# V projected for four heads at a time in a ring of ten key-block slots

**Trace summary.** One profiled execution on the slowest core, in us unless ns is written; L12 is line 12 of the kernel. 1 busy time (PEld: TensorE's weight loads), 2 busy tenths in 40 slices (PEclk: granted clock), 3 DMA queues, 4 the chain that ended last, 5 costly groups with the idle time before them and its releaser, 6 DMA issues.

```text
span 286.4 us, 5266 instructions; the slowest of 8 cores (285.7 to 286.4 us)
## 1 busy us (share of the span) xinstructions
PE 280.3 (98%) x1770; PEld 254.5 (89%) x1770; DVE 217.1 (76%) x447; ACT 186.7 (65%) x363; POOL 186.3 (65%) x155
## 2 busy tenths in 40 slices
PE   7999999999999999999999999999999999999995
PEld 7878988888989898989989898989898999899995
DVE  5778798787868777787868787777868686576874
ACT  1558688677795956667667667676665756584452
POOL 3603869755738196987969696979798786481200
PEclk9999999999999999999999999999999999999999
DMA  7851666748666454545475353447352513300002
GB/s 175 220 165 38 165 136 172 173 107 227 136 183 163 127 129 108 133 103 132 116 192 166 82 143 105 119 126 196 105 129 71 128 45 95 92 2 1 0 2 73
DMA packets 19690, 34.23 MB, mean 120 GB/s; under 512 B 4624, under 2 KB 6672, under 8 KB 19664
## 3 DMA queue, kind: packets, MB, share of 16 engines
q1 hardware_dynamic: 19136, 32.79, 45.3%
q0 software_dynamic: 384, 0.98, 1.4%
q10 hardware_dynamic: 144, 0.13, 0.1%
HBM read 13.70 MB, written 0.52 MB: 50 GB/s over the span
## 4 chain that ended last, share of the span: by engine, by line
PE 85%; DVE 4%; SPq 4%; DMA 2%; ACT 2%; issue 2%; POOL 1%; DVEq 0%; POOLq 0%; ACTq 0%
PE pj L805 38%; PE scores L805 17%; PE z_bank L940 16%; PE scores L971 4%; SPq L432 4%; DMA arena<-probs 2%; PE pj L981 2%; PE z_bank L822 2%; PE pj L816 2%; PE scores L908 1%; PE z_bank L925 1%; DVE probs L749 1%; PE pj L893 1%; ACT k_hi L613 1%; PE scores L835 1%
## 5 line engine op out<-in xcount | busy, mean ns | idle before, releaser
L553 POOL TENSOR_TENSOR probsT_lo<-arena,probsT_hi 128x1024 fp32r<-128x1024 f32 (+3 forms) x60 | 92.4, 1574 | 51.6 <-ACT probsT_hi L646 51.6
L635 ACT ACTIVATE probs<-scores,neg_max 128x256 f32<-128x256 f32 (+3 forms) x60 | 47.8, 796 | 27.6 <-DVE neg_max L740 27.4
L740 DVE CUSTOM_DVE_ANT_0 scores<-scores,hidden_keys 128x256 f32<-128x256 f32 (+1 forms) x64 | 52.6, 824 | 13.2 <-PE scores L805 13.1
L749 DVE STREAM_TRANSPOSE probs<-probs 128x256 f32<-128x256 f32 (+3 forms) x60 | 50.4, 842 | 12.8 <-ACT probs L635 12.6
L646 ACT ACTIVATE probsT_hi<-arena 128x1024 fp32r<-128x1024 f32 (+3 forms) x60 | 42.4, 734 | 0.6 <-DMA arena<-probs 0.5
L621 ACT ACTIVATE v_hi<-pj 128x512 fp32r<-128x512 f32 x32 | 19.1, 598 | 28.7 <-PE pj L805 26.4
L805 PE MATMUL pj<-xT_hi,w_qk_hi 128*128 128x512 f32 x90 | 35.5, 394 | 0.1
L805 PE MATMUL pj<-xT_lo,w_qk_hi 128*128 128x512 f32 x90 | 35.3, 393 | 0.0
L940 PE MATMUL z_bank<-probsT_lo,v_hi 128*128 128x64 f32 (+3 forms) x112 | 35.2, 315 | 0.0
L940 PE MATMUL z_bank<-probsT_hi,v_lo 128*128 128x64 f32 (+3 forms) x112 | 35.2, 314 | 0.0
L805 PE MATMUL scores<-k_hi,q_hi 128*128 128x512 f32 (+1 forms) x96 | 34.8, 362 | 0.4 <-ACT probs L635 0.3
(11 more groups left out here) (124 smaller groups left out, 702.2 us busy)
## 6 DMA issues: line engine op xcount, KB each, us to landing
arena<-probs SPq DMA_DIRECT2D x228, 80.0 KB, 2.1
raw_qkv<-wqkv SPq DMA_DIRECT2D x24, 256.0 KB, 3.5
raw_ff<-w SPq DMA_DIRECT2D x3, 704.0 KB, 6.8
raw_o<-wo SPq DMA_DIRECT2D x8, 256.0 KB, 3.6
raw_ff<-w SPq DMA_DIRECT2D x2, 640.0 KB, 5.8
arena<-xk SPq DMA_DIRECT2D x4, 256.0 KB, 4.5
arena<-probs POOLq DMA_DIRECT2D x12, 80.0 KB, 2.8
stream<-xq SPq DMA_DIRECT2D x1, 512.0 KB, 5.6
```

Of the source, the lines that this page charges most:

```text
L553: gp.tensor_tensor(turned_probs("lo", r), cells_of(turned[h % 2], r), turned_probs("hi", r).bitcast(f32), ALU.subtract).then_inc(pl_done, 1)
L635: sc.activation(cells_of(probs[h % 2][:, :], i), by_cell(src), ACT.Exp, bias=neg_max[:, h, i:i + 1], scale=-1.0, accum_out=row).then_inc(s ...
L740: ve.tensor_tensor_reduce(out=tile, in0=tile, in1=hidden_keys[:, S - keys_of(i):], scale=1.0, scalar=LARGEST, op0=ALU.add, op1=ALU.min, ac ...
L749: ve.transpose(own, own).then_inc(tr_done, 1)
```

**Timings so far.**

| | before |
|---|---|
| time, median of 3 | 288.31 us (288.19 to 288.31) |
| profiled execution, its own time | 288.23 us |
| its span on the slowest core | 286.4 us |
| TensorE matmul busy, instructions | 280.3 us (98%), 1770 |
| VectorE, ScalarE, GpSimd busy | 217.1, 186.7, 186.3 us |
| granted TensorE clock | 1.00 |

**Computes.**

```python
x = x + attn(layernorm(x)); x = x + ffn(layernorm(x))
# attn
k = einsum('ihd,bpd->biph', W_K, x); q = einsum('ihd,bpd->biph', W_Q, x); v = einsum('ihd,bpd->biph', W_V, x)
scores = einsum('biph,biqh->biqp', k, q)                  # masked to p <= q
attn = softmax(masked / sqrt(d_head))
z = einsum('biqp,biph->biqh', attn, v)                    # 16 heads, d_head 128
out = einsum('df,bqf->bqd', W_O, z_flat)
# ffn, h = 704
hidden = sigmoid(x @ quant(w1).T) * (x @ quant(w2).T);  out = hidden @ quant(w3).T
```

**Change tried.** For pairs 2 to 7 most of V is made by a new kind of step, VV: one key block for four heads (two neighbouring pairs) in matmuls of 512 columns, where a V step was two key blocks for two heads in matmuls of 256. Set c holds four key blocks (0 to 3 for even c, 4 to 7 for odd c) of pairs c+2 and c+3. The rest (pairs 0 and 1, the upper half of pairs 2 and 7) stays in V steps. The two buffers of V become a ring of ten slots of one key block by four heads. The V weights of two pairs lie side by side in one tile; their order of arrival changes, and from head 6 on GpSimd splits weights and quantises ahead of the low parts of the turned probabilities. The turned probabilities of the last head lie in xT, and the scratch space of software DMA is given as 8192 bytes. Which steps stand in a head, and in which order, is unchanged: two steps of V or VV.

```diff
+WIDE = NG - 3
+V_SLOTS = 10
+SPLIT_FIRST = 6
+SLOT_ORDER = (4, 5, 0, 1, 2, 3, 6, 7, 8, 9)
+
+
 def v_step(t, i):
 
-    return ((t + 1) // HG, i) if t % HG else (t // HG, HG + i)
+    if t < 3:
+        return ("V", 1, HG * (t - 1) + i)
+    if t == 3:
+        return ("V", 2, HG + i)
+    if t < 4 + 2 * WIDE:
+        return ("VV", (t - 4) // 2, HG * (t % 2) + i)
+    return ("V", NG - 1, HG + i)
+
+
+def v_maker(pair, kb):
+
+    if pair < 2 or (pair == 2 and kb >= KB // 2) or (pair == NG - 1 and kb >= KB // 2):
+        return ("V", pair, kb // 2)
+    return ("VV", pair - 2 if (pair - 2) % 2 == kb // (KB // 2) else pair - 3, kb % (KB // 2))
+
+
+def v_slot(pair, kb):
+
+    kind, c, u = v_maker(pair, kb)
+    if kind == "VV":
+        return SLOT_ORDER[(KB // 2 * c + u) % V_SLOTS], pair % 2
+    if kb >= KB // 2 and pair in (0, NG - 1):
+        return 4 + (kb - KB // 2) // 2, kb % 2
+    return kb + (2 if kb >= KB // 2 else 0), pair % 2
+
+
+def v_last_reader(kind, c, u):
+
+    if kind == "VV":
+        return 2 * c + 1 + 2 * (u // 2)
+    return 2 * WIDE + 1 if c == NG - 1 else None
 
 
 def w_step(t, i):
 
-    if t % HG == 0:
-        return ("qk_0", t // HG + 1) if i == 0 else ("o", t // HG)
-    return ("qk_1", (t + 1) // HG) if i == 0 else ("v", (t + 3) // HG)
+    if i == 0:
+        return (f"qk_{t % HG}", (t + 1) // HG if t % HG else t // HG + 1)
+    if t < 5:
+        return [("o", 0), ("v", 2), ("o", 1), ("v", 3), ("o", 2)][t]
+    if t == LAST - 1:
+        return "o", NG - 1
+    return ("v", t // HG + 1) if t % HG == 0 else ("o", (t - 1) // HG if t > 5 else NG)
...
-QUANT_SLOT = {4 + FF_FROM + n: (n // 3, n % 3) for n in range(9)}
+QUANT_SLOT = {5 + FF_FROM + n: (n // 3, n % 3) for n in range(9)}
...
-        w_v = {(k, n): sb(f"w_v_{k}_{n}", [P, DT, GW], f32r) for k in range(2) for n in HL}
+        w_v = {n: sb(f"w_v_{n}", [P, DT, 2 * GW], f32r) for n in HL}
-        v = {(b, n): sb(f"v_{b}_{n}", [P, KB, GW], f32r) for b in range(2) for n in HL}
+        v = {n: sb(f"v_{n}", [P, V_SLOTS, 2 * GW], f32r) for n in HL}
-        lastT = {n: v[0, n][:, :, :].rearrange("p a b -> p (a b)").rearrange("p (n q) -> p n q", q=Q) for n in HL}
+        lastT = {n: xT[n][:, :, :].rearrange("p a b -> p (a b)").rearrange("p (n q) -> p n q", q=Q) for n in HL}
...
+        def w_v_of(n, g):
+            return w_v[n][:, :, g % 2 * GW:(g % 2 + 1) * GW]
+
+        def v_heads(n, h, kb):
+            slot, at = v_slot(h // HG, kb)
+            at = at * GW + h % HG * DH
+            return v[n][:, slot, at:at + DH]
+
+        def v_made(n, kind, c, u):
+
+            if kind == "VV":
+                slot = SLOT_ORDER[(KB // 2 * c + u) % V_SLOTS]
+                return v[n][:, slot, :].rearrange("p (a b) -> p a b", b=GW)
+            (slot, at), (other, _) = v_slot(c, 2 * u), v_slot(c, 2 * u + 1)
+            if slot == other:
+                return v[n][:, slot, :].rearrange("p (a b) -> p a b", b=GW)
+            return v[n][:, slot:slot + 2, at * GW:(at + 1) * GW]
...
+                if t >= SPLIT_FIRST:
+                    for i in range(2 * (t < LAST)):
+                        if w_step(t, i) in W_AT:
+                            split(w_step(t, i))
+                    if t in QUANT_SLOT:
+                        quantise(*QUANT_SLOT[t])
                 for n in range(QT * (t > 0)):
                     turned_lo(t - 1, n)
...
-                        act.wait_ge(av_done, AV_AT["AV", HG * (h - 2) + 1, QT - 1] + 1)
+                elif kind in ("V", "VV"):
+                    if v_last_reader(kind, h, i) is not None:
+
+                        act.wait_ge(av_done, AV_AT["AV", v_last_reader(kind, h, i), QT - 1] + 1)
...
+                elif kind == "VV":
+                    kb = KB // 2 * (h % 2) + i
+                    pj_free(pe, kind, h, i)
+                    if i == 0:
+                        pe.wait_ge(w_split, W_AT["v", h + 3] + 1)
+                    product(pj_bank(kind, h, i)[:, :],
+                            [(lambda n, t=t: xT[n][:, t, kb * P:(kb + 1) * P], lambda n, t=t: w_v[n][:, t, :])
+                             for t in range(DT)]).then_inc(pj_done, 1)
...
-                        pj_ready(pe, pj_out, "V", h // HG, r)
+                        pj_ready(pe, pj_out, *v_maker(h // HG, 2 * r + 1))
...
-    nc = bacc.Bacc("TRN2", target_bir_lowering=False, num_devices=1)
+    nc = bacc.Bacc("TRN2", target_bir_lowering=False, num_devices=1, dynamic_dma_scratch_size=8192)
```

More of the change, by code:

```diff
@@ L158, in all_steps @@
             if kind == "V":
-                step = (kind, *v_step(t + at, i))
+                step = v_step(t + at, i)
             else:
@@ L189 @@
 DVE_STEPS = all_steps(DVE_BEFORE, DVE_HEAD, DVE_AFTER, LIMITS)
-PJ = [s for s in PE_STEPS if s[0] in ("V", "QK", "O", "T")]
+PJ = [s for s in PE_STEPS if s[0] in ("V", "VV", "QK", "O", "T")]
 PJ_AT = {s: n for n, s in enumerate(PJ)}
 AV_AT = {s: n for n, s in enumerate(s for s in PE_STEPS if s[0] == "AV")}
-HI_AT = {s: n for n, s in enumerate(s for s in ACT_STEPS if s[0] in ("V", "QK", "T"))}
+HI_AT = {s: n for n, s in enumerate(s for s in ACT_STEPS if s[0] in ("V", "VV", "QK", "T"))}
 Z_AT = {s: n for n, s in enumerate(s for s in ACT_STEPS if s[0] == "AE")}
-assert PJ == [s for s in DVE_STEPS if s[0] in ("V", "QK", "O", "T")]
-assert list(HI_AT) == [s for s in PJ if s[0] in ("V", "QK", "T")]
+assert PJ == [s for s in DVE_STEPS if s[0] in ("V", "VV", "QK", "O", "T")]
+assert list(HI_AT) == [s for s in PJ if s[0] in ("V", "VV", "QK", "T")]
 assert list(Z_AT) == [s for s in DVE_STEPS if s[0] == "AE"]
@@ L371, in flat4 @@
             return t[:, :, :, :].rearrange("p a b c -> p (a b c)")
-        def w_raw(part):
-            return raw_o[:, :] if part == "o" else raw_qkv[:, {"qk_0": slice(0, QKW), "qk_1": slice(QKW, 2 * QKW),
-                                                              "v": slice(2 * QKW, 2 * QKW + VW)}[part]]
+        def w_v_of(n, g):
[12 more added lines that the diff above has]
+            return v[n][:, slot:slot + 2, at * GW:(at + 1) * GW]
+        def w_raw(part):
+            if part == "o":
+                return raw_o[:, :]
+            if part == "v":
+                return raw_qkv[:, 2 * QKW:2 * QKW + VW].rearrange("p (t c) -> p t c", t=DT)
+            return raw_qkv[:, 0:QKW] if part == "qk_0" else raw_qkv[:, QKW:2 * QKW]
         def w_place(part, g, n):
             if part == "v":
-                return flat(w_v[g % 2, n])
+                return w_v_of(n, g)
             if part == "o":
@@ L573, in _ @@
                             move(pool, t, a, c)
-                if t < LAST:
+                if t < SPLIT_FIRST:
                     for i in range(2):
@@ L581, in _ @@
                         gp.memset(raw_ff[:, i * FP + F:(i + 1) * FP], 0.0).then_inc(ff_pad, 1)
-                if t in QUANT_SLOT:
-                    quantise(*QUANT_SLOT[t])
             for n in range(XN, XN + HALVES):
@@ L599, in _ @@
                         if part == "v" and g >= 2:
-                            pj_ready(act, pj_done, "V", g - 2, HG * 2 - 1)
+                            pj_ready(act, pj_done, "V" if g < 4 else "VV", g - 2 if g < 4 else g - 4, KB // 2 - 1)
                         if part == "o" and g >= 2:
@@ L614, in _ @@
                                   scale=-SCALE if i == 1 else 1.0).then_inc(pj_hi, 1)
-                elif kind == "V":
-                    if h >= 2:
-                        act.wait_ge(av_done, AV_AT["AV", HG * (h - 2) + 1, QT - 1] + 1)
+                elif kind in ("V", "VV"):
+                    if v_last_reader(kind, h, i) is not None:
+                        act.wait_ge(av_done, AV_AT["AV", v_last_reader(kind, h, i), QT - 1] + 1)
                     pj_ready(act, pj_done, kind, h, i)
-                    dst = v[h % 2, "hi"][:, 2 * i:2 * i + 2, :].rearrange("p a b -> p (a b)")
-                    sc.activation(dst, pj_bank(kind, h, i)[:, :], ACT.Copy).then_inc(pj_hi, 1)
+                    sc.activation(v_made("hi", kind, h, i), pj_bank(kind, h, i)[:, :].rearrange("p (a b) -> p a b", b=GW),
+                                  ACT.Copy).then_inc(pj_hi, 1)
                 elif kind == "S":
@@ L648, in _ @@
                     cols = turned_columns(i)
-                    if i == 0:
-                        act.wait_ge(av_done, AV_AT["AV", 13, QT - 1] + 1)
                     if i >= PT_RING:
@@ L728, in _ @@
                     lo_part(qk_part("lo", i), pj_bank(kind, h, i)[:, :], qk_part("hi", i), pj_out, -SCALE if i == 1 else None)
-                elif kind == "V":
+                elif kind in ("V", "VV"):
                     dve.wait_ge(pj_hi, HI_AT[kind, h, i] + 1)
-                    hi, lo = (v[h % 2, n][:, 2 * i:2 * i + 2, :].rearrange("p a b -> p (a b)") for n in HL)
-                    lo_part(lo, pj_bank(kind, h, i)[:, :], hi, pj_out)
+                    lo_part(v_made("lo", kind, h, i), pj_bank(kind, h, i)[:, :].rearrange("p (a b) -> p a b", b=GW),
```

(18 more changed lines are left out.)

**Estimate beforehand.** TensorE was taken to bound the kernel, so only its own time and new waits counted: 288.3 less 1.1 for wide V steps plus 1.3 for two AV waits gives 288.5 us, range 287.5 to 289.7.

**Effect.** The kernel now needs 4.5% more time.

| | before | after |
|---|---|---|
| time, median | 288.31 us | 301.73 us |
| ratio to before | | 1.0449 (1.0425 to 1.0474) |
| profiled execution, its own time and span | 288.23, 286.4 us | 301.52, 299.7 us |
| TensorE matmul busy, instructions | 280.3 us, 1770 | 285.0 us, 1650 |
| mean granted TensorE clock, slowest core | 1.00 | 0.983 |

The kernel became 13.4 us slower. The after page's 40 slices show where: PE has two holes (the digits 3 and 6 inside the row), each with a lower clock in or behind it.

A forecast was written before the change was run, and what follows sets the result against it.

The forecast's parts named there:

- Wide V steps save 0.055 us each, 1.1 us in all.: TensorE's V steps: the same columns in 512-column matmuls save about 0.055 us a step, 1.1 us over 20 steps.
- The low part of V, made in the last step of the head before, holds AV for 0.65 us in two heads.: First AV of a head, key block 7 of pairs 3 and 5: TensorE idles 0.65 us for VectorE, 1.3 us in all.
- The V weights come about 2 us ahead of their use.: GpSimd's splits for pairs 4 to 7: two end at 154.6 at the earliest, V step at 156.65; no wait expected.
- The other moved waits have more slack than that.: All remaining moved waits: claimed more slack than the about 2 us of the V weights, so no cost counted.
- The strongest way to a slower kernel, 290.5 us by late V weights.: Late high parts on ScalarE delay GpSimd's splits; TensorE waits another 0.5 us in each of four heads; slower overall: 0.25.
- The clock at full speed throughout.: TensorE's matmuls where the change acts: taken to run without a gap at the full granted clock; no clock loss counted.

**Why the prediction was wrong.**

The prediction said 288.5 us, range 287.5 to 289.7; measured were 301.73 us, against 288.31 before. Main cause: the change shifts by one head the table that says in which head the feed-forward weights are quantised (turned ternary, on GpSimd). On GpSimd this moves nothing, since the quantising was at the same time written ahead of the low parts of the turned probabilities. But SyncE issues the loads of those weights by the same table, and two of them now stand behind the 16 moves (the DMAs that turn the probabilities of a head) instead of ahead of them: the first was issued at 155.27 us, not at 143.63. GpSimd stands 6.9 and 6.0 us for the two landings in heads 9 and 12, the low parts behind them come late, AV (the product of probabilities and V) waits for those, and TensorE loses 6.2 us in head 10 and 5.9 us in head 13. Two runs show it. The kernel before, with nothing of V changed and only these loads behind the moves, took 298.1 us, 9.8 us more. The changed kernel, with only these loads put ahead of the moves again, took 289.3 us: 12.4 of the 13.4 us came back.

- *Wide V steps save 0.055 us each, 1.1 us in all.* Right. A head with two such steps took 15.42 us instead of 15.54, 0.12 us less for two steps, 1.2 us over ten heads.
- *The low part of V, made in the last step of the head before, holds AV for 0.65 us in two heads.* Right in mechanism and size: AV started 0.64 us late in heads 8 and 12. With early loads and the upper key blocks of V made from block 7 down as well, these heads fell from 16.1 to 15.5 us and the kernel from 289.3 to 288.0 us.
- *The V weights come about 2 us ahead of their use.* Right that no wait on them is in the changed kernel's trace, but the slack was smaller: in head 8 they were ready at 140.00 and wanted at 141.51, 1.5 us, and with AV on time 0.9 us (139.90 and 140.75). GpSimd had first waited 1.2 us for a high part from ScalarE. With the quantising put ahead of the next head's splits, TensorE waited three times for the V weights, 6.7 us in total, and the kernel took 299.2 us.
- *"The other moved waits have more slack than that."* This is the step that failed, and it was put down without a row. One moved wait was GpSimd's wait for the landing of the next feed-forward weights. Before, their load was issued at 143.63 and wanted at 154.53, 10.9 us later, where such a load took at most 7.1 us to land: a slack of 3.8 us or more. After, it was issued at 155.27, wanted at 156.1 and there at 163.0: 6.9 us too late. That GpSimd quantises ahead of the low parts is new in the program text only; it ran them in the same order before.
- *The strongest way to a slower kernel, 290.5 us by late V weights.* Not what happened; the cost came by another buffer of the same engine, and was six times the price named.
- *The clock at full speed throughout.* It wasn't. In head 10 TensorE stood 3.8 and 1.1 us (170.07 and 171.83, less the ends of the matmuls before), 4.9 of the 6.3 us by which that head exceeds its neighbours; about 1.4 us are the stretch behind, at a granted clock down to 0.50, where matmuls of 512 columns were 0.43 us apart instead of 0.23. The Trainium skill, "TensorE: Matmul & The Clock Gate", section "What's actually happening", has two levels, 1.2 and 2.4 GHz, set by how busy the engine was; the trace agrees with those two levels.

The 3.6 us between the 9.8 us of the load's place and the full 13.4 are small terms; the heads 4 to 14 hold 2.4 of them, the rest lies before and behind. The two waits for V and the wide steps nearly cancel. Head 10 is 0.6 us longer than in the run of the kernel before with late loads: there the load took 7.0 us from its issue to GpSimd's start on it, in the changed kernel 7.8. Head 13 is 1.1 us longer: AV started almost as late (3.16 and 3.28 us into the head), but the clock stayed low for longer, 0.50 from 224 to 228 us, where that run, in which the head began 1.5 us earlier, had 0.68 from 224 to 226 and 1.00 behind. Why a load lands later, or the clock stays low longer, was not isolated.

Head 14 is 0.3 to 0.4 us longer in the changed kernel and in both runs with early loads. Their traces show another load that came later: the last output weights, issued at 243.53 us behind 32 moves, in the kernel before at 216.75. ScalarE stands 3.3 us for them, its later work and VectorE's move back, and the first matmul of the output projection starts at 251.45, just behind VectorE's low part of V, 0.40 us after the matmul before it instead of 0.23. This chain is read from traces; no run tests it.

```profile
246.34 0.63 ACT L670 ACTIVATE w_o_hi<-raw_o 128x512 fp32r<-128x512 f32 x1 [3.28 <-DMA raw_o<-wo]
```
```profile
250.72 0.68 DVE L753 TENSOR_TENSOR v_lo<-pj,v_hi 128x512 fp32r<-128x512 f32 x1
```

**What to carry to other kernels.**

When a table that orders the work is shifted, look up every engine whose program reads it, the queue that issues the loads too. When work moves in the program of an in-order engine, write out the order in which it then runs: here "ahead of the low parts, one head later" was no move at all for GpSimd, and a move behind 16 DMAs for the load. List what each moved piece waits for, not only how long it runs, and follow each wait to where its transfer is issued: behind the batch, the load was issued 10.7 us after the quantising that freed its buffer had ended (144.59). The pace of a wide matmul is a small gain (0.12 us a head here); one wait on the bottleneck engine was worth fifty of them, and part of that was paid in the clock.

**What the runs showed of the hardware.**

In these runs the length of a halt of TensorE does not by itself say whether the granted clock falls behind it. With the quantising put behind the low parts it stood once for 2.0 us (no matmul starts between 141.3 and 143.5), and from 144 to 148 us the granted clock was 0.57 and 0.58, a mean of the two levels (0.50 from 145 to 147); the gap of 0.64 us in the changed kernel left it at 1.00. But in the same run it stood for 2.5 us later (no matmul starts between 211.5 and 214.3) and the clock stayed at 1.00. The windows of that run:

```profile
144.00:146.00 2.00, 2.00 (x7) 1.56 (x6) 0.00 (x0) 0.23 (x1) 0.00 (x0) 0.57 0.49 118
146.00:148.00 2.00, 2.00 (x7) 1.57 (x6) 0.77 (x2) 0.37 (x1) 0.00 (x0) 0.58 0.53 128
148.00:150.00 2.00, 2.00 (x14) 1.74 (x13) 0.69 (x1) 1.87 (x3) 0.14 (x1) 1.00 0.52 123
...
212.00:214.00 2.00, 0.00 (x0) 0.00 (x0) 1.76 (x2) 0.69 (x3) 2.00 (x2) 1.00 0.54 164
214.00:216.00 2.00, 1.71 (x8) 1.44 (x9) 0.06 (x1) 0.00 (x0) 0.14 (x1) 1.00 0.93 293
```

The Trainium skill, "TensorE: Matmul & The Clock Gate", section "Back-to-back issue gap", gives N / 2.4 + 2.5 ns as the gap of a single, isolated matmul of N columns at full clock. By that, as an estimate, two of 256 columns in place of one of 512 would cost 2.5 ns more, 0.3 us over the 120 wide matmuls. Here they were 0.120 and 0.229 us apart, so the pair cost about 10 ns more, and the measured 1.2 us decides.
